# Moving the sum of gelu squares, the attention norm's steps and the weight sums in a macaron layer kernel

### What does this kernel compute?

```python
def _ternary_linear(x, w):
    alpha = jnp.mean(jnp.abs(w))
    w_q = jnp.sign(w) * (jnp.abs(w) > 0.5 * alpha)       # value of w + stop_gradient(w_t - w)
    rms = jnp.sqrt(jnp.sum(x * x, axis=-1, keepdims=True)) / jnp.sqrt(d)
    return jnp.einsum('bsd,fd->bsf', x / (rms + 1e-8), w_q)

def _L0_ffn_ref(x, w_up, w_down):                         # w_up 4096x1024, w_down 1024x4096
    h = jax.nn.gelu(_ternary_linear(x, w_up), approximate=False)
    return _ternary_linear(h, w_down)

def _L0_attn_ref(embeddings, guidance):                   # guidance 512x1024
    diffs = embeddings[:, 1:, :] - embeddings[:, :-1, :]  # the "steps"
    windows = the last 8 diffs of each position
    mag = jnp.linalg.norm(windows, axis=-1, keepdims=True)
    normed = windows / mag
    combined = pos_weights * jnp.tanh(mag * 2.0)
    g_weights = softmax(2.0 * cosine(normed, guidance))
    blended = 0.6 * normed + 0.4 * g_weights @ guidance
    return (blended * combined).sum(window) / combined.sum(window)

x = x + 0.5 * ffn(layernorm(x)); x = x + attn(layernorm(x)); x = x + 0.5 * ffn(layernorm(x))   # x: 8x4096x1024
```

### Which lines change?

The two matmuls that sum the gelu squares go from behind the first half of the first quarter to behind its second half, in both passes, and the second norm's variance tree on VectorE goes ahead of `ffn_scale` (on ScalarE its squares ahead of the root). The attention norm's variance matmul goes from behind pair 9 to behind pair 10, its root from 10 to 11, reciprocal from 11 to 12 and scaling from 12 to 13; the steps go from behind pair 13 to behind the whole loop, into the time of the second matmul, followed by the split of the next block's rows and only then by the magnitude tree. In the opening the 8 sums of |w_down| are made in 16 halves of 4 instructions, one or two behind each pair from 5 to 15, and the fourth ternary tile is made ahead of the scale.

```diff
@@ VectorE, opening @@
         ternary_down(2)
+        ternary_down(3)
         ffn_scale(0)
-        ternary_down(3)
         ffn_out(0, 0, X[0], (s_res[0], 16))
@@ VectorE, main loop, behind the first feed-forward's pairs @@
                 n2_centre(i)
+            if i >= 0:
+                n2_var(i)
             if nx:
                 ffn_scale(f)
-            if i >= 0:
-                n2_var(i)
-            if nx:
                 ffn_out(f, 0, X[b % 2], (s_res[b % 2], 16 * (b // 2 + 1)))
@@ VectorE, main loop, second feed-forward @@
-                    if p == 11:
+                    if p == 12:
                         na_scale(i + 1)
-                    if p == 12:
+                    if p == 13:
                         na_rows(i + 1)
-                    if p == 13:
-                        na_steps(i + 1)
-
-            if nx:
-                na_mag(i + 1)
+
+            if nx:
+                na_steps(i + 1)
             if n1:
                 n1_rows(i + 2)
+            if nx:
+                na_mag(i + 1)
             if i >= 0:
                 ffn_scale(f)
@@ ScalarE @@
-        def abs_sum(n):
+        def abs_half(m):
+            n = m // 2
             g = SUMS[n]
             e.wait_ge(s_wd[g], 16)
-            for h in range(8):
+            for h in range(4 * (m % 2), 4 * (m % 2) + 4):
                 if n:
                     e.wait_ge(s_absd, 8 * n + h - 7)
                 e.activation(junk[:, h, :], dn[g % 4][:, 512 * h:512 * h + 512], AF.Abs,
                              accum_out=wsum[:, 64 + 8 * n + h:65 + 8 * n + h]).then_inc(s_absd, 1)
+        HALVES = {5: (0,), 6: (1,), 7: (2, 3), 8: (4,), 9: (5, 6), 10: (7,), 11: (8, 9), 12: (10,),
+                  13: (11, 12), 14: (13,), 15: (14, 15)}
...
             ffn_pair(0, p)
-            if p == 5:
-                abs_sum(0)
-            if p == 7:
-                abs_sum(1)
-                abs_sum(2)
-            if p == 9:
-                abs_sum(3)
-                abs_sum(4)
-            if p == 11:
-                abs_sum(5)
-                abs_sum(6)
-            if p == 13:
-                abs_sum(7)
+            for m in HALVES.get(p, ()):
+                abs_half(m)
...
+                e.wait_ge(s_c2, i + 1)
+                square(sq, dl, s_q2)
                 if nx:
                     ffn_root(f)
                 if i >= 0:
-                    e.wait_ge(s_c2, i + 1)
-                    square(sq, dl, s_q2)
                     if i >= 1:
...
-                    if p == 10:
+                    if p == 11:
                         e.wait_ge(s_va, b + 1)
                         wait(e, s_a2, 2 * b)
                         e.activation(sB, ST[:, 0:B], AF.Sqrt, bias=eps5).then_inc(s_ra, 1)
@@ TensorE, ffn_quarter @@
                     inst = e.matmul(out, w, g_l[:, ft, :], start=False, stop=(ft == FT - 1))
-                if q == 0 and h == 0:
-                    e.wait_ge(s_acc, 16 * f + 16)
-                    if f:
-                        e.wait_ge(s_rt, f)
-                    if f % 2:
-                        e.wait_ge(s_ie, FIRST + 8 * (f // 2) + 7)
-                    e.matmul(IB[:, 0:B], ones, acc[:, 0:B], start=True, stop=False)
-                    e.matmul(IB[:, 0:B], ones, acc[:, B:2 * B], start=False, stop=True).then_inc(s_ssq, 1)
             if halves[-1] == 1:
                 inst.then_inc(s_mm2, 1)
+            if q == 0 and halves[-1] == 1:
+                e.wait_ge(s_acc, 16 * f + 16)
+                if f:
+                    e.wait_ge(s_rt, f)
+                if f % 2:
+                    e.wait_ge(s_ie, FIRST + 8 * (f // 2) + 7)
+                e.matmul(IB[:, 0:B], ones, acc[:, 0:B], start=True, stop=False)
+                e.matmul(IB[:, 0:B], ones, acc[:, B:2 * B], start=False, stop=True).then_inc(s_ssq, 1)
@@ TensorE, main loop @@
-                    if p == 9:
+                    if p == 10:
                         e.wait_ge(s_ua, 3 * b + 3)
                         e.wait_ge(s_ca, b + 1)
                         spread(ST[:, 0:B], sq[:, 0:B], s_va)
```

More of the change, by code:

```diff
@@ L735, in vector_prog @@
                 n2_centre(i)
-            if nx:
-                ffn_scale(f)
             if i >= 0:
@@ L740, in vector_prog @@
             if nx:
+                ffn_scale(f)
                 ffn_out(f, 0, X[b % 2], (s_res[b % 2], 16 * (b // 2 + 1)))
@@ L767, in vector_prog @@
                         na_var(i + 1)
-                    if p == 11:
+                    if p == 12:
                         na_scale(i + 1)
-                    if p == 12:
+                    if p == 13:
                         na_rows(i + 1)
-                    if p == 13:
-                        na_steps(i + 1)
+            if nx:
+                na_steps(i + 1)
+            if n1:
+                n1_rows(i + 2)
             if nx:
                 na_mag(i + 1)
-            if n1:
-                n1_rows(i + 2)
             if i >= 0:
```

### Where does the old version spend its time?

One profiled execution on the slowest core, in us unless ns is written; L12 is line 12 of the kernel. 1 busy time (PEld: TensorE's weight loads), 2 busy tenths in 40 slices (PEclk: granted clock), 3 DMA queues, 4 the chain that ended last, 5 costly groups with the idle time before them and its releaser, 6 DMA issues.

```text
span 4469.7 us, 84242 instructions; the slowest of 8 cores (4461.4 to 4469.7 us)
## 1 busy us (share of the span) xinstructions
PE 4187.0 (94%) x34982; PEld 3604.7 (81%) x34982; DVE 2646.1 (59%) x3547; ACT 1019.3 (23%) x1626; POOL 2.3 (0%) x17
## 2 busy tenths in 40 slices
PE   2667999999999999999999999999999999999979
PEld 2446888888888888888888888888888888878868
DVE  7776555655555565655556565565655556565553
ACT  1412212222221222212122221212222122122211
POOL 0000000000000000000000000000000000000000
PEclk9778999999999999999999999999999999999989
DMA  5520000000000000000000000000000000000000
GB/s 180 187 95 1 1 29 1 11 20 1 29 1 29 1 1 29 1 29 1 29 1 1 29 1 29 1 29 1 1 29 1 29 1 29 1 1 20 1 10 11
DMA packets 54747, 101.86 MB, mean 23 GB/s; under 512 B 1120, under 2 KB 50272, under 8 KB 51808
## 3 DMA queue, kind: packets, MB, share of 16 engines
q1 hardware_dynamic: 54368, 96.47, 6.6%
HBM read 79.69 MB, written 16.78 MB: 22 GB/s over the span
## 4 chain that ended last, share of the span: by engine, by line
PE 75%; DVE 12%; issue 6%; ACT 5%; DMA 1%; DVEq 0%; SPq 0%; ACTq 0%
PE bank L1002 19%; PE bank L1003 19%; PE bank L983 13%; PE bank L984 13%; PE bank L1051 5%; PE bank L1026 5%; DVE g_l L362 3%; ACT g L807 2%; DVE g_h L360 2%; DVE acc L369 1%; ACT g L828 1%; DMA up<-wupP 1%; DVE ln L458 1%; PE bank L954 1%; DVE sq L328 1%
## 5 line engine op out<-in xcount | busy, mean ns | idle before, releaser
L983 PE MATMUL bank<-xn_h,w8u 128*128 128x256 bf16 x8192 | 1813.9, 274 | 70.6 <-ACT g L828 41.6
L1002 PE MATMUL bank<-g_h,w8d 128*128 128x256 bf16 x8192 | 1806.3, 273 | 28.6 <-DVE g_l L362 20.7
L984 PE MATMUL bank<-xn_l,w8u 128*128 128x256 bf16 x8192 | 1813.6, 274 | 0.0
L1003 PE MATMUL bank<-g_l,w8d 128*128 128x256 bf16 x8192 | 1805.8, 273 | 0.0
L983 PEld LDWEIGHTS bank<-xn_h,w8u 128*128 128x128 fp8e4 x8192 | 806.0, 98 | 172.2 <-issue 73.3
L1002 PEld LDWEIGHTS bank<-g_h,w8d 128*128 128x128 fp8e4 x8192 | 804.2, 98 | 135.8 <-issue 39.6
L1003 PEld LDWEIGHTS bank<-g_l,w8d 128*128 128x128 fp8e4 x8192 | 804.1, 98 | 113.3 <-issue 11.3
L984 PEld LDWEIGHTS bank<-xn_l,w8u 128*128 128x128 fp8e4 x8192 | 805.8, 98 | 107.2 <-issue 0.3
L369 DVE TENSOR_TENSOR acc<-acc,g 128x512 f32<-128x512 f32 x480 | 332.5, 693 | 433.1 <-ACT g L807 433.1
L807 ACT ACTIVATE g<-g 128x512 f32<-128x512 f32 x512 | 322.3, 630 | 1148.3 <-DVE g_l L362 1148.3
L360 DVE CAST g_h<-g 128x512 bf16<-128x512 f32 x512 | 215.8, 421 | 441.4 <-ACT g L828 438.7
(11 more groups left out here) (157 smaller groups left out, 2013.8 us busy)
## 6 DMA issues: line engine op xcount, KB each, us to landing
dn<-wdnP SPq DMA_DIRECT2D x12, 2048.0 KB, 9.2
cb<-xT SPq DMA_DIRECT2D x16, 1024.0 KB, 8.7
up<-wupP SPq DMA_DIRECT2D x8, 2048.0 KB, 35.9
X<-xT SPq DMA_DIRECT2D x16, 1024.0 KB, 5.6
out<-X SPq DMA_DIRECT2D x16, 1024.0 KB, 4.5
gsT<-guidT SPq DMA_DIRECT2D x1, 2048.0 KB, 8.9
gd<-guid SPq DMA_DIRECT2D x1, 2048.0 KB, 9.2
```

Source lines behind the costliest of these rows:

```text
L983: e.matmul(out, w, xn_h[:, t * B:(t + 1) * B], start=(t == 0), stop=False)
L984: inst = e.matmul(out, w, xn_l[:, t * B:(t + 1) * B], start=False, stop=(t == DT - 1))
L1002: e.matmul(out, w, g_h[:, ft, :], start=(ft == 0), stop=False)
L1003: inst = e.matmul(out, w, g_l[:, ft, :], start=False, stop=(ft == FT - 1))
```

### What were the times without the change?

| | |
|---|---|
| time, median of 3 (lowest to highest) | 4472.46 us (4467.85 to 5216.34) |
| profiled execution, its own time | 4471.26 us |
| its span, slowest core (all cores) | 4469.7 us (4461.4 to 4469.7) |
| granted TensorE clock, mean | 0.980 to 0.981 on all cores |
| TensorE matmul busy | 4187.0 us, 94% |
| VectorE busy | 2646.1 us, 59% |
| ScalarE busy | 1019.3 us, 23% |

### What was expected?

The prediction took TensorE to bound the kernel from 480 us on, and summed 4472.5 - 57.1 (three waits) + 4 (leftovers) + 8.4 (opening) to about 4428 us, with a range of 4412 to 4456 us.

### Faster or slower?

The kernel needs nearly the same time, 0.29% less.

| | before | changed |
|---|---|---|
| ratio of times (95% interval), 20 runs each | 1 | 0.9971 (0.9961 to 0.9981) |
| median time of those runs | 4480.4 us | 4459.28 us |
| profiled execution: span, slowest core | 4469.7 us | 4456.1 us |
| granted TensorE clock, mean of the cores | 0.980 to 0.981 | 0.977 to 0.979 |
| TensorE matmul busy | 4187.0 us | 4191.5 us |

The medians are taken over all runs, of which some on either side were slowed by a lower clock of a whole die; the ratio leaves those out. The change is faster by 0.3%, not by the forecast 1.0%.

The account below looks back on a forecast made before the run.

Parts of the forecast that it names:

- the block it read: Old-trace middle block whose last accumulation ends at 556.1 us and first quarter near 566.3 us; used to time the tree.
- 4 us in all for leftovers: Allowance added to the forecast sum, about 4 us, beside the tight meeting of magnitude tree and magnitude matmuls.
- VectorE's 8.6 us of work in a row: Steps, row split and tree on VectorE between last accumulation and magnitude matmuls, claimed to take about 8.6 us.
- the 0.8 us by which TensorE was to gain on VectorE: Before the magnitude matmuls, TensorE was to be 3.8 us earlier and VectorE about 3 us.
- the 566.3 it names: Time in us near which the first quarter ended in the old trace; tree wanted near 562.2 after the change.
- its way to 4485 us: Strongest opposing case: longer queue before magnitude matmuls, TensorE waiting 4 us a block, plus slower opening; no separate chance given.
- The three old waits: Middle blocks: TensorE waits for low part (1.38 us), norm's squared rows (1.28), last gelu square (1.15); 57.1 us removed.
- The opening: Sums of |w_down| in halves: exposed time 22 us instead of about 13.6, second threshold and everything behind 8.4 us later.

### Why was the prediction wrong: the right waits went, and an unforeseen one came with a clock drop?

**The main cause.** TensorE bounds the kernel, and the change took three waits of TensorE on VectorE away, 57.1 us in 15 blocks. But it also put the attention norm's steps, a 3.5 us row split and the magnitude tree (the additions that the magnitude matmuls start from) in a row behind the last gelu accumulation, so TensorE reaches the magnitude matmuls before the tree is done. It waits 1.63 us a block there, 24.5 us in all, and in 9 of the 15 blocks its granted clock then falls to half for some 3 us, about 15 us more. With the tree ahead of the row split, nothing else altered, the wait shrank to 0.43 us, no clock drop was left, and the kernel took 0.9893 of the time before (0.9864 to 0.9921) where the change takes 0.9971 (0.9961 to 0.9981). With the similarity matmuls ahead of the magnitude matmuls instead, and VectorE as in the change, the wait went altogether and the ratio was 0.9865 (0.9836 to 0.9893).

**The step that failed.** The prediction held that in the block it read the magnitude tree would end near 561.7 us and be wanted by TensorE near 562.2 us, and allowed 4 us in all for leftovers. VectorE's 8.6 us of work in a row was right to the tenth: from 560.58 us, where the steps begin, to 569.20 us. Wrong was when TensorE would want it. The prediction's two times put the magnitude matmuls 9.1 us behind the end of the last accumulation: the distance that the old trace has in the block that was read, 9.86 us (556.10 to 565.96), less the 0.8 us by which TensorE was to gain on VectorE. In the changed trace TensorE is ready for the magnitudes, with the gelu square sums done, 7.0 us behind it (567.66 - 560.66). The block that was read is one of four in which the clock drops at the waits that the change takes away. In the 11 middle blocks of the old trace without a drop the distance is 8.18 us. Here are (start, duration, line, operation) the magnitude matmul of the block that was read and, of a block without a drop, the last accumulation (ending at 1084.05) and the magnitude matmul:

```profile
565.96 0.60 PE L1143 MATMUL bank<-sq,ones 128*128 128x256 f32 x2
...
1083.36 0.69 DVE L369 TENSOR_TENSOR acc<-acc,g 128x512 f32<-128x512 f32 x1 [0.89 <-ACT g L807]
...
1092.23 0.60 PE L1143 MATMUL bank<-sq,ones 128*128 128x256 f32 x2
```

Such a drop goes with the wait that brings it, and with it goes the slack that VectorE seemed to have: 1.7 of the 2.1 us. The other 0.4 us are that TensorE gained 1.2 us on VectorE and not 0.8. Read from a block without a drop, the same reckoning would have had the tree 1.2 us late. (Two of the prediction's sums are slightly off besides: 562.2 is 3.8 less than 566.0 and not than the 566.3 it names, and its way to 4485 us adds up to 4484.)

**The clock was not in the sum at all.** The forecast priced waits by their idle time. With the gelu square sums moved alone (and, with them, the second norm's variance tree and the fourth ternary tile), 17.0 us of idle time went, and another 9.8 us of busy time, 6.0 of it with the drops; that kernel's 15 blocks took 26.8 us less, more than the 20.7 us that the whole change gains there. So the move of the sums earned its wait and more, while the rest of the change gave 6.1 us of that back: it removed 40.1 us of waits, and brought 30.7 us of new ones and 15.5 us of busy time. The Trainium skill, "TensorE: Matmul & The Clock Gate", Part 1, lists two states of TensorE's clock gate, 1.2 GHz when the engine has been idle and 2.4 GHz when it is busy; the trace agrees on the two rates (granted clock 0.50 and 1.0). That a wait of 1.6 to 2.0 us is enough, in some blocks and not in others, is what the runs here add.

**What was right.** The three old waits fell to nothing as forecast. The new gelu wait of 0.41 us a block, 6.2 us in all, is over the 4 us that were allowed for all leftovers. The opening was forecast 8.4 us slower, because half pieces behind even pairs have no ternary pass beside them on VectorE. It was 7.1 us; with whole pieces again the first ternary pass on w_down began at 185.2 instead of 192.6 us on the same core.

**The sum as it should have been:** -57.1 + 24.5 + 6.2 + 5.6 of busy time (9 blocks with a clock drop instead of 4, less an estimated 0.25 us for each of the 15 waits that are fewer) + 7.1 for the opening = -13.7 us, beside -13.6 us measured in the spans.

**What stays open.** The gelu wait appeared where the norm's root moved to pair 11, and it is absent in the kernel with the gelu square sums moved alone, whose norm stays at its old pairs; that the root's two table loads on ScalarE cause it was read from the timeline but not tried. Why the clock falls in some blocks and not in others was not tried either.

### What carries over to other kernels?

When a change takes a wait off the engine that bounds the kernel, that engine reaches its next meeting point earlier: reckon again, from the nominal pace and not from the old trace's end times, whether the other engine's queue is done there, and put what is awaited ahead of what is not. Price a wait of TensorE by its idle time and by the slower matmuls behind it. Where a producer will be late by one or two microseconds, work that doesn't need it can fill the gap on the waiting engine; here that took 4410.7 us in the profile, where making the tree ahead of the split took 4423.1 us, though the intervals of the two ratios overlap. And before slack is read from one block of a trace, look at the granted clock in that block and at the same distance in the others.

### What did the runs show of the hardware?

In the kernel with only the sums moved, the middle blocks hold 30 single waits of TensorE of 1.0 to 1.8 us, none less than some 30 us from the next, and none brought a drop of its granted clock. In the changed kernel the waits at the magnitude matmuls brought one in 9 of 15 blocks: in all six with a wait of 1.7 to 2.0 us, in three of the eight with 1.6 us, and not in the one with 0.28 us. In the kernel before, two waits of some 1.3 and 1.1 us, 0.6 us apart, brought one in 4 of 15. So the length of a wait alone did not decide it. Each drop went to 0.50 of full speed and lasted some 3 us; behind the new wait it came 0.5 to 1.7 us after the work had begun again, and stretched the 16 similarity matmuls from 7.11 us to between 8.4 and 8.8 us.
